# Second attention: the order of ScalarE and VectorE work around a projection, two slots of the schedule, and the place of a load

## The chip, the cores and the metric

The kernel runs on one core of one Trainium2 chip. The metric is the device time of one launch in microseconds. Engines are called PE (TensorE), ACT (ScalarE), DVE (VectorE), POOL (GpSimd) and SP (SyncE, which here only issues transfers).

## The reference

Two transformer layers over `x` of shape (4, 512, 512), all in float32. The change lies in the attention of the second layer:

```python
qkv = x @ w_qkv                                  # (4, 512, 3*512), 16 heads of 32
q = q / sqrt(32)
scores = einsum('bqhd,bkhd->bhqk', q, k)         # causal
attn = softmax(where(causal, scores, NEG))
out = einsum('bhqk,bkhd->bqhd', attn, v).reshape(b, s, 512)
x = x + out @ w_out + mlp(x)                     # the mlp's sum is ready in DRAM by then
```

Its input is the layer-normed sum after the first layer (a grouped attention and a mixture of eight experts), which the stages before have computed.

## The kernel before

Four stages follow one another: the first attention with the routing, the experts, the mlp of the second layer, and `second_attention`. Matrix products keep float32 accuracy by splitting each operand into a high part in the reduced type `float32r` and a low part that holds the rest; three products (high high, high low, low high) are summed in PSUM.

`second_attention` works on 64 heads (4 batches of 16) in 16 groups of four. It is software-pipelined: each engine runs a loop over steps `s`, and step `s` holds the scores of head `s`, the transposes of the probabilities of head `s-1`, and the product with the values of head `s-2`. Causal masking makes the 4 x 4 tiles of a head triangular: the scores come in rows of tiles 3, 2, 0 and 1 with 512, 384, 128 and 256 columns. Per head:

- PE (`scores`, lines 2137 and 2140) writes the rows into two PSUM banks, `s_ps`; rows 3 and 1 use one bank, so row 1 waits for the exponent of row 3. The next head's rows 2 and 0 wait for all four exponents.
- DVE (`maximum`, line 2024) takes each row's negated maximum, ACT (`exponent`, line 1950) its exponents.
- PE (`transposes`, line 2147) turns the probabilities into `t_ps`, first four tiles (512 columns, part 0), then six (768 columns, part 1). ACT copies them as the high part (`t_hi`, `pt_hi`, line 1958), DVE subtracts to get the low part (`t_lo`, `pt_lo`, line 2029). The part-1 transposes of head `s-1` go into the columns that `t_lo(s-2, 1)` reads, so they wait for it.
- PE (`values`, line 2156) multiplies both parts with a strip of values (`v_strip`).

Beside these there are jobs, placed by the table `SLOT` in places A to D of a step; all engines follow the same table. `("q", g)` and `("k", g)` are projections for group `g` (12 matmuls of 512 columns, line 2123), `("v", b, t)` are the value rows, `("rows", ...)` and `("back", ...)` transpose the output (four transposes each, line 2101), `("out", b, t)` is the output projection. They share two PSUM banks, `pj`, in turns. On PE, place A lies behind the scores of rows 3, 2 and 0, B behind the first transposes, and C and D at the end of the step. A q or k job needs a high half from ACT (`high`, line 1936), a low half from DVE (`low`, line 2006), and then SP's `move`: it stores both halves to DRAM (line 1891), waits for that, and loads them back in three transfers as a stack for the scores (line 1898), each group into one of two buffers. The first scores of a group wait for the stacks of q and of k. ACT and DVE handle a C job of step `s-1` in step `s`: ACT behind the exponents of rows 3, 2 and 0, DVE behind the maxima of rows 3, 2 and 0 and ahead of `t_lo(s-2, 1)`.

The transposed input of a batch (`x2t_hi`, `x2t_lo`, 1 MB each, line 1882) lies in one buffer. The next batch's is loaded when the last k projection of the batch, group 3, 7 or 11, has been made. All of the stage's loads and stores go through SP's queue in the order of the table.

Of the kernel before, what the change touches and what calls it, by code (L numbers as in the profile page):

```python
# [14 lines left out]
BATCH, SEQ, D = 4, 512, 512  # L15
# [57 lines left out]
def build(nc, x, wq, bq, wk, bk, wv, bv, wo, bo, w_gate, w1, w3, w2, w_qkv, w_out, w_fc, w_proj, cos, sin, out):  # L73
# [1700 lines left out]
    def second_attention(W):  # L1774
        NH = BATCH * D // HD
        GROUPS = NH // HPG
        PER = GROUPS // BATCH
# [36 lines left out]
        SLOT = {}  # L1814
        for g in range(GROUPS):
            if g:
                SLOT[(4 * g - 4, "C")] = ("q", g, 0)
                SLOT[(4 * g - 3, "C")] = ("k", g, 0)
            SLOT[(4 * g + 4, "B")] = ("rows", 2 * g, 0)
            SLOT[(4 * g + 6, "B")] = ("rows", 2 * g + 1, 0)  # L1820
            SLOT[(4 * g + 7, "A")] = ("back", g, 0)
        for b in range(BATCH):
            end_ = 16 * b + 19
            last_ = b == BATCH - 1
            for t, at in enumerate(((end_, "C"), (end_ + 1, "A"), (end_ + 1, "C") if last_ else (end_ + 2, "A"),
                                    (end_ + 2, "A") if last_ else (end_ + 3, "A"))):
                SLOT[at] = ("out", b, t)
            if b:
                for t, at in enumerate(((-4, "A"), (-3, "A"), (-2, "C"), (-1, "A"))):
                    spot = (16 * b + at[0], at[1])  # L1830
                    SLOT[spot if spot not in SLOT else (spot[0], "D")] = ("v", b, t)
        number = {}
# [47 lines left out]
        def load_xt(eng, b):  # L1880
            for t, src in zip(xt, xt1_d):
                eng.dma_start(t[:].bitcast(F32).rearrange("p k n -> p (k n)"), src[b]).then_inc(xt_in, 16)
# [5 lines left out]
        def sp(eng):  # L1888
            def move(w, g):
                freed(eng, (w, g, 0))  # L1890
                eng.dma_start(moved[w][g], plain[w][:].bitcast(F32)).then_inc(moved_out[w], 16)
                if g:
                    eng.wait_ge(stack_in[w], 48 * g)
                if g >= 2:
                    eng.wait_ge(s_done, 3 * HPG * (g - 1))
                eng.wait_ge(moved_out[w], 16 * (g + 1))
                for n, s_ in enumerate(STACK[w]):
                    eng.dma_start(stack[w][n * HD:(n + 1) * HD, g % 2].bitcast(F32),
                                  moved[w][g][:, s_, :].rearrange("(j d) n -> d j n", d=HD)).then_inc(stack_in[w], 16)

            def handle(job):
                what, g, t = job
                if what in "qk":
                    move(what, g)
                    if what == "k" and g % PER == PER - 1 and g + 1 < GROUPS:
                        made(eng, job)
                        load_xt(eng, g // PER + 1)
                elif what == "out":
                    n = RT * g + t
                    freed(eng, job)  # L1910
                    eng.dma_start(dst_t[n], res[:, n % 2, :]).then_inc(stored[n % 2], 16)
                    if n + 2 < NT:
                        eng.wait_ge(stored[n % 2], 16 * (n // 2 + 1))
                        load_res(eng, n + 2)

            load_res(eng, 0)
            load_res(eng, 1)
            for job in LEAD:
                handle(job)
            for s in range(LAST):  # L1920
                for place in "ABCD":
                    if (s, place) in SLOT:
                        handle(SLOT[(s, place)])
            for q in range(2):
                eng.wait_ge(stored[q], 16 * NT // 2)
# [4 lines left out]
        def act(eng):  # L1930
            def high(job):
                w, g, _ = job
                made(eng, job)
                if g:
                    eng.wait_ge(moved_out[w], 16 * g)
                nc.scalar.activation(plain[w][:, 0, :], bank(job), ACT.Copy, scale=SCALE if w == "q" else 1.0).then_inc(qh_done, 1)

            def strip_hi(g):
                freed(eng, ("v", g // PER, RT - 1))
                freed(eng, ("v", g // PER, RT - 2))  # L1940
                if g >= 2:
                    eng.wait_ge(pv_done, HPG * (g - 1))
                for pair in range(2):
                    last = nc.scalar.copy(strip_of(g, pair, 0), v_of(g, pair))
                last.then_inc(vh_done, 1)

            def exponent(s, i):
                q, (g, j) = s % 2, divmod(s, HPG)
                eng.wait_ge(max_done, RT * s + {3: 1, 2: 3, 0: 3, 1: 4}[i])
                nc.scalar.activation(pr[:, q, P_AT[i]:P_AT[i] + WIDTH[i]], s_of(s, i), ACT.Exp, bias=nmax[:, q, i:i + 1],  # L1950
                                     accum_out=rsum[:, g % 2, i, j:j + 1]).then_inc(exp_done, 1)

            def t_hi(m, part):
                eng.wait_ge(t_done, 2 * m + part + 1)
                if m >= 2:
                    eng.wait_ge(pv_done, m - 1)
                c = slice(0, SEQ) if part == 0 else slice(SEQ, TRI)
                nc.scalar.copy(pth[:, m % 2, c], t_ps[:, c]).then_inc(th_done, 1)  # L1958

            def job_at(s, place):  # L1960
                job = SLOT.get((s, place))
                if job is None:
                    return
                what, g, t = job
                if what in "qk":
                    high(job)
                elif what == "back":
                    made(eng, job)
                    if g >= PER:
                        made(eng, ("out", g // PER - 1, RT - 1))  # L1970
                    nc.scalar.copy(oth[:, g % PER, :], bank(job)).then_inc(oh_done, 1)

            high(("q", 0, 0))
            high(("k", 0, 0))
            strip_hi(0)
            for s in range(LAST):
                if s >= 4 and s % 2 == 0 and (s - 4) // 2 < NH // 2:
                    p = (s - 4) // 2
                    eng.wait_ge(pv_done, 2 * p + 2)
                    if p:  # L1980
                        made(eng, ("rows", p - 1, 0))
                    nc.scalar.copy(oraw[:], o_ps[:]).then_inc(oraw_done, 1)
                if s < NH:
                    if s >= 2:
                        eng.wait_ge(t_done, 2 * (s - 1))
                    if s % HPG == 0 and s >= 2 * HPG:
                        eng.wait_ge(rinv_done, s // 2 - 2)
                    exponent(s, 3)
                    exponent(s, 2)
                    exponent(s, 0)  # L1990
                job_at(s - 1, "C")
                job_at(s, "A")
                if 0 <= s - 1 < NH:
                    t_hi(s - 1, 0)
                if s < NH:
                    exponent(s, 1)
                if 0 <= s - 1 < NH:
                    t_hi(s - 1, 1)
                if strips_at(s) is not None:
                    strip_hi(strips_at(s))  # L2000

        def dve(eng):
# [19 lines left out]
            def maximum(s, i):  # L2022
                eng.wait_ge(s_done, 3 * s + {3: 1, 2: 2, 0: 2, 1: 3}[i])
                eng.tensor_reduce(nmax[:, s % 2, i:i + 1], s_of(s, i), AX, ALU.max, negate=True).then_inc(max_done, 1)  # L2024

            def t_lo(m, part):
                eng.wait_ge(th_done, 2 * m + part + 1)
                c = slice(0, SEQ) if part == 0 else slice(SEQ, TRI)
                eng.tensor_tensor(ptl[:, m % 2, c], t_ps[:, c], pth[:, m % 2, c].bitcast(F32), ALU.subtract).then_inc(tl_done, 1)  # L2029
# [39 lines left out]
                v_copy(("v", 0, t))  # L2069
            strip_lo(0)  # L2070
            for s in range(LAST):
                if s < NH:
                    maximum(s, 3)
                    maximum(s, 2)
                    maximum(s, 0)
                job_at(s - 1, "C")
                job_at(s - 1, "D")
                if 0 <= s - 2 < NH:
                    t_lo(s - 2, 1)
                job_at(s, "A")  # L2080
                if s < NH:
                    maximum(s, 1)
                if 0 <= s - 1 < NH:
                    t_lo(s - 1, 0)
                job_at(s, "B")
                if strips_at(s) is not None:
                    strip_lo(strips_at(s))
# [194 lines left out]
```

## Time and profile before

| | us |
|---|---|
| median of 3 runs | 1719.1 (1715.98 to 1722.13) |
| the profiled execution | 1714.37 |
| its span | 1712.3 |
| PE busy | 1506.1 (88%) |
| DVE busy | 982.5 (57%) |
| ACT busy | 784.2 (46%) |

The span is the time between the first and the last instruction of the profiled execution. The shares are means over four stages with different limits: PE's busy tenths are 9 through the experts' stage in the middle, and 7 to 8 in the last third, which holds the second attention. The profile also gives PE's granted clock in tenths of full speed, and for an engine's idle time what ended it.

### The profile page before, as it was taken

How to read it: one execution, taken by the hardware profiler on the slowest of the kernel's cores; microseconds unless marked ns; L12 is line 12 of the kernel's file. 1: busy time of each engine (PE TensorE's matmuls, PEld its weight loads, DVE VectorE, ACT ScalarE, POOL GpSimd, SP SyncE). 2: the span in 40 equal slices, each digit the busy share in tenths (PEclk: the TensorE clock that was granted, in tenths of full speed). 3: DMA queues.
4: the chain of work that ended last, by engine and by line, in shares of the span. 5: the costliest groups of instructions: out<-in, count | busy, mean ns of one | idle time of the engine just before them, and what ended most of it. 6: DMA issues, size and time to landing. Idle time of an engine off the chain costs nothing.

```text
span 1712.3 us, 25443 instructions
## 1 busy us (share of the span) xinstructions
PE 1506.1 (88%) x9236; PEld 1305.9 (76%) x9236; DVE 982.5 (57%) x1427; ACT 784.2 (46%) x1380; POOL 317.3 (19%) x341
## 2 busy tenths in 40 slices
PE   5789898899999999999996889968778887978987
PEld 4667697799999999999995667756666666756765
DVE  6677355476666666566654555424545545655564
ACT  3366354344444443544443444524535544544463
POOL 7605310463445330000001221000000000000000
PEclk9989899899999999999998999987889989989999
DMA  6825488576665766566653444333332432432431
GB/s 204 254 66 167 146 281 292 189 234 228 233 230 201 243 229 206 200 228 214 206 198 111 148 172 171 123 98 92 92 112 68 117 125 79 124 117 74 114 108 37
DMA packets 169019, 279.67 MB, mean 163 GB/s; under 512 B 10737, under 2 KB 94193, under 8 KB 166898
## 3 DMA queue, kind: packets, MB, share of 16 engines
q1 hardware_dynamic: 153954, 235.19, 42.8%
q0 software_dynamic: 9552, 33.04, 5.6%
q10 hardware_dynamic: 5440, 10.49, 1.6%
q8 instruction: 43, 0.70, 0.2%
q14 instruction: 30, 0.25, 0.1%
HBM read 218.38 MB, written 60.29 MB: 163 GB/s over the span
## 4 chain that ended last, share of the span: by engine, by line
PE 63%; DVE 14%; DMA 8%; ACT 8%; issue 5%; SPq 1%; POOL 0%; ACTq 0%; DVEq 0%; POOLq 0%
PE up L1442 24%; PE y_ps L1459 12%; PE pj_l L2123 9%; PE t_ps_l L2147 3%; PE o_ps_l L2156 3%; DVE nmax_l L2024 3%; ACT p_l L1950 3%; DMA x<-r_d 2%; DVE pt_lo_l L2029 2%; PE mlp_ps L1753 2%; PE hid_ps L1737 2%; PE pj_l L989 2%; DMA w_raw<-in_L_ffn_w 2%; DMA x2t_lo<-xt_lo 2%; DVE w_lo L1371 2%
## 5 line engine op out<-in xcount | busy, mean ns | idle before, releaser
L1442 PE MATMUL up<-xs_hi,w_hi 128*128 128x256 f32 x1280 | 359.8, 281 | 10.6 <-DVE w_lo L1371 7.7
L1442 PE MATMUL up<-xs_lo,w_hi 128*128 128x256 f32 x1280 | 358.6, 280 | 0.0
L1442 PE MATMUL up<-xs_hi,w_lo 128*128 128x256 f32 x1280 | 358.5, 280 | 0.0
L1371 DVE TENSOR_TENSOR w_lo<-w_raw,w_hi 128x3072 fp32r<-128x3072 f32 x80 | 271.3, 3392 | 121.7 <-ACT w_hi L1315 121.1
L1442 PEld LDWEIGHTS up<-xs_hi,w_hi 128*128 128x128 f32 x1280 | 242.2, 189 | 17.8 <-DVE w_lo L1371 10.3
L1442 PEld LDWEIGHTS up<-xs_lo,w_hi 128*128 128x128 f32 x1280 | 242.0, 189 | 2.8
L1442 PEld LDWEIGHTS up<-xs_hi,w_lo 128*128 128x128 f32 x1280 | 242.0, 189 | 0.0
L1950 ACT ACTIVATE p_l<-s_ps_l,nmax_l 128x512 f32<-128x512 f32 (+3 forms) x256 | 132.9, 525 | 224.4 <-DVE nmax_l L2024 217.6
L1315 ACT CAST w_hi<-w_raw 128x3072 fp32r<-128x3072 f32 x80 | 221.5, 2769 | 29.9 <-DMA w_raw<-in_L_ffn_w 16.5
L2024 DVE TENSOR_REDUCE nmax_l<-s_ps_l 128x1 f32<-128x512 f32 (+3 forms) x256 | 113.7, 483 | 147.0 <-PE s_ps_l L2140 146.7
L2147 PE MATMUL t_ps_l<-ident,p_l 128*128 128x128 f32 x640 | 101.8, 294 | 61.0 <-DVE pt_lo_l L2029 60.9
L1336 ACT ACTIVATE silu<-up 128x512 f32<-128x512 f32 x80 | 48.0, 600 | 220.0 <-PE up L1442 220.0
L2147 PEld LDWEIGHTS t_ps_l<-ident,p_l 128*128 128x128 f32 x640 | 77.6, 150 | 69.7 <-DVE pt_lo_l L2029 66.4
L1459 PE MATMUL y_ps<-w_hi,h_hi 128*128 128x512 f32 x320 | 128.9, 403 | 0.0
L1459 PE MATMUL y_ps<-w_hi,h_lo 128*128 128x512 f32 x320 | 127.0, 397 | 0.0
L1459 PE MATMUL y_ps<-w_lo,h_hi 128*128 128x512 f32 x320 | 127.0, 397 | 0.0
L1958 ACT CAST pt_hi_l<-t_ps_l 128x512 fp32r<-128x512 f32 (+1 forms) x128 | 89.2, 697 | 40.0 <-PE t_ps_l L2147 39.4
L2029 DVE TENSOR_TENSOR pt_lo_l<-t_ps_l,pt_hi_l 128x512 fp32r<-128x512 f32 (+1 forms) x128 | 104.2, 814 | 3.9 <-ACT pt_hi_l L1958 3.9
L2156 PE MATMUL o_ps_l<-pt_hi_l,v_strip 128*128 128x512 f32 (+3 forms) x256 | 98.4, 395 | 0.6 <-DVE pt_lo_l L2029 0.6
L1396 DVE TENSOR_TENSOR h<-silu,up 128x512 f32<-128x512 f32 x80 | 54.6, 683 | 75.8 <-ACT silu L1336 75.8
L2137 PE MATMUL s_ps_l<-k_stack,q_stack 96*128 96x512 f32 (+3 forms) x256 | 76.4, 369 | 21.9 <-issue 8.7
L2156 PE MATMUL o_ps_l<-pt_lo_l,v_strip 128*128 128x512 f32 (+3 forms) x256 | 83.0, 349 | 0.0
(302 smaller groups left out, 2979.0 us busy)
## 6 DMA issues: line engine op xcount, KB each, us to landing
w_raw<-in_L_ffn_w SPq DMA_DIRECT2D x240, 512.0 KB, 5.2
q_stack<-q_moved SPq DMA_DIRECT2D x60, 256.0 KB, 4.2
k_stack<-k_moved SPq DMA_DIRECT2D x60, 256.0 KB, 4.2
q_moved<-q_hi_lo SPq DMA_DIRECT2D x20, 512.0 KB, 2.6
k_moved<-k_hi_lo SPq DMA_DIRECT2D x20, 512.0 KB, 2.6
y_d<-y_rows ACTq DMA_DIRECT2D x20, 512.0 KB, 3.4
xin<-in_L_attn_x SPq DMA_DIRECT2D x4, 1024.0 KB, 6.5
xn_d<-xin SPq DMA_DIRECT2D x4, 1024.0 KB, 4.7
```

What stands on the lines that cost most here:

```text
L1315: nc.scalar.copy(whi[s][:], raw[:, r, :]).then_inc(whi_done, 1)
L1371: eng.tensor_tensor(wlo[s][:], raw[:, r, :], whi[s][:].bitcast(F32), ALU.subtract).then_inc(wlo_done, 1)
L1442: last = eng.matmul(up_ps[q][n][:, j * SLOTS:(j + 1) * SLOTS], w[s][:, at], v[:, k, :], start=(step == 0), stop=(step == 3 * KC - 1))
L1459: last = eng.matmul(y_ps[:, h, :], v[:, q, at], w[c][:, wat], start=(c == 0 and step == 0), stop=(c == CH - 1 and step == 3 * CSUB - 1))
L1950: nc.scalar.activation(pr[:, q, P_AT[i]:P_AT[i] + WIDTH[i]], s_of(s, i), ACT.Exp, bias=nmax[:, q, i:i + 1], accum_out=rsum[:, g % 2, i, j: ...
L1958: nc.scalar.copy(pth[:, m % 2, c], t_ps[:, c]).then_inc(th_done, 1)
L2024: eng.tensor_reduce(nmax[:, s % 2, i:i + 1], s_of(s, i), AX, ALU.max, negate=True).then_inc(max_done, 1)
L2029: eng.tensor_tensor(ptl[:, m % 2, c], t_ps[:, c], pth[:, m % 2, c].bitcast(F32), ALU.subtract).then_inc(tl_done, 1)
L2123: last = eng.matmul(o, a, b_, start=(n == 0), stop=(n == len(terms) - 1))
L2137: eng.matmul(s_of(s, i), stack["q"][:, g % 2, j, i * P:(i + 1) * P], stack["k"][:, g % 2, j, 0:WIDTH[i]], start=(i == tiles[0]), stop=False)
L2147: last = eng.transpose(t_ps[:, at:at + P], pr[:, m % 2, P_AT[i] + k * P:P_AT[i] + (k + 1) * P], ident[:])
L2156: last = eng.matmul(o_ps[:, k * P:SEQ], strip[:, g % 2, k, pair, 64 * jj:64 * jj + P], part[:, m % 2, c], start=(jj == 0 and k == 0 and pa ...
```

## The change

In the table, q and k of the groups with `g % 4` equal to 0 or 3 come one step earlier, and the last two value jobs of a batch go from (14, "C") and (15, "D") to (14, "A") and (14, "C"), counted from 16 steps before the batch. In SP's queue the load of the next input is issued ahead of k's move. On ACT, a C job is handled ahead of the exponents of rows 3, 2 and 0. On DVE, where the step before held a C or D job, `t_lo(s-2, 1)` comes ahead of the maxima; elsewhere the order stays.

```diff
             if g:
-                SLOT[(4 * g - 4, "C")] = ("q", g, 0)
-                SLOT[(4 * g - 3, "C")] = ("k", g, 0)
+                at = 4 * g - (4 if g % PER in (1, 2) else 5)
+                SLOT[(at, "C")] = ("q", g, 0)
+                SLOT[(at + 1, "C")] = ("k", g, 0)
...
             if b:
-                for t, at in enumerate(((-4, "A"), (-3, "A"), (-2, "C"), (-1, "A"))):
+                for t, at in enumerate(((-4, "A"), (-3, "A"), (-2, "A"), (-2, "C"))):
                     spot = (16 * b + at[0], at[1])
                     SLOT[spot if spot not in SLOT else (spot[0], "D")] = ("v", b, t)
...
                 what, g, t = job
                 if what in "qk":
-                    move(what, g)
                     if what == "k" and g % PER == PER - 1 and g + 1 < GROUPS:
                         made(eng, job)
                         load_xt(eng, g // PER + 1)
+                    move(what, g)
...
                     if s % HPG == 0 and s >= 2 * HPG:
                         eng.wait_ge(rinv_done, s // 2 - 2)
+                job_at(s - 1, "C")
+                if s < NH:
                     exponent(s, 3)
                     exponent(s, 2)
                     exponent(s, 0)
-                job_at(s - 1, "C")
                 job_at(s, "A")
...
             for s in range(LAST):
+                late = (s - 1, "C") in SLOT or (s - 1, "D") in SLOT
+                if late and 0 <= s - 2 < NH:
+                    t_lo(s - 2, 1)
                 if s < NH:
                     maximum(s, 3)
                     maximum(s, 2)
                     maximum(s, 0)
+                if not late and 0 <= s - 2 < NH:
+                    t_lo(s - 2, 1)
                 job_at(s - 1, "C")
                 job_at(s - 1, "D")
-                if 0 <= s - 2 < NH:
-                    t_lo(s - 2, 1)
                 job_at(s, "A")
```

## Rows read from the trace of the kernel before

**Rows 1.** The page: the span, and the chain of waits by engine.
```profile
span 1712.3 us, 25443 instructions
...
PE 63%; DVE 14%; DMA 8%; ACT 8%; issue 5%; SPq 1%; POOL 0%; ACTq 0%; DVEq 0%; POOLq 0%
```

**Rows 2.** Busy time and clock of the stretch that holds the head loop.
```profile
core 0: us, PE busy (x) PEld busy (x) DVE busy (x) ACT busy (x) POOL busy (x), PEclk, DMA share, GB/s
...
1152.39:1677.99 525.60, 434.49 (x2374) 354.83 (x2374) 285.43 (x562) 263.51 (x732) 0.00 (x0) 0.90 0.34 100
```

**Rows 3.** Groups by line: busy, mean ns of one, idle before, releaser.
```profile
L2147 PE MATMUL t_ps_l<-ident,p_l 128*128 128x128 f32 x640 | 101.8, 294 | 61.0 <-DVE pt_lo_l L2029 60.9
```

**Rows 4.** Timeline of step 9: start, us, engine, line, [idle before, releaser].
```profile
1219.16 0.39 PE L2137 MATMUL s_ps_l<-k_stack,q_stack 96*128 96x512 f32 x1
...
1219.66 1.35 DVE L2024 TENSOR_REDUCE nmax_l<-s_ps_l 128x1 f32<-128x512 f32 x3 [2.10 <-PE s_ps_l L2140]
...
1221.28 0.38 PE L2137 MATMUL s_ps_l<-k_stack,q_stack 96*128 96x256 f32 x1 [0.33 <-ACT p_l L1950]
...
1222.02 0.60 ACT L1936 ACTIVATE q_hi_lo<-pj_l 128x512 fp32r<-128x512 f32 x1
...
1222.65 0.69 DVE L2006 SCALAR_TENSOR_TENSOR q_hi_lo<-pj_l,q_hi_lo 128x512 fp32r<-128x512 f32 x1 [1.64 <-ACT q_hi_lo L1936]
1223.26 0.95 DVE L2029 TENSOR_TENSOR pt_lo_l<-t_ps_l,pt_hi_l 128x768 fp32r<-128x768 f32 x1
...
1224.26 0.87 PE L2147 MATMUL t_ps_l<-ident,p_l 128*128 128x128 f32 x6 [2.53 <-DVE pt_lo_l L2029]
```

**Rows 5.** Timeline of the end of step 8, ACT.
```profile
1215.95 0.82 ACT L1958 CAST pt_hi_l<-t_ps_l 128x768 fp32r<-128x768 f32 x1
```

**Rows 6.** Timeline: part-1 transposes behind a late low part.
```profile
1171.55 1.54 PE L2147 MATMUL t_ps_l<-ident,p_l 128*128 128x128 f32 x6 [2.53 <-DVE pt_lo_l L2029]
...
1282.88 0.87 PE L2147 MATMUL t_ps_l<-ident,p_l 128*128 128x128 f32 x6 [0.79 <-DVE pt_lo_l L2029]
...
1656.45 0.90 PE L2147 MATMUL t_ps_l<-ident,p_l 128*128 128x128 f32 x3 [2.53 <-DVE pt_lo_l L2029]
```

**Rows 7.** Busy time and clock of steps 8, 9, 57, 58 and 61.
```profile
1212.06:1219.16 7.10, 6.93 (x42) 5.71 (x42) 4.37 (x10) 4.53 (x13) 0.00 (x0) 1.00 0.00 0
1219.16:1230.12 10.96, 8.10 (x38) 6.32 (x37) 3.84 (x7) 4.61 (x12) 0.00 (x0) 0.84 0.37 114
1642.00:1651.35 9.35, 6.48 (x38) 5.13 (x37) 3.83 (x7) 4.60 (x12) 0.00 (x0) 1.00 0.27 97
1651.35:1659.29 7.94, 5.41 (x30) 4.63 (x29) 4.93 (x10) 4.47 (x13) 0.00 (x0) 0.77 0.41 119
...
1668.85:1673.69 4.84, 3.78 (x28) 2.96 (x26) 4.15 (x9) 3.35 (x11) 0.00 (x0) 1.00 0.00 0
```

**Rows 8.** Timeline: the first scores of two groups.
```profile
1179.97 0.47 PE L2137 MATMUL s_ps_l<-k_stack,q_stack 96*128 96x512 f32 x1 [0.54 <-issue]
...
1634.90 0.47 PE L2137 MATMUL s_ps_l<-k_stack,q_stack 96*128 96x512 f32 x1 [1.24 <-issue]
```

**Rows 9.** Timeline of SP's queue around the first input load, and its users.
```profile
1234.34 0.34 SPq L1891 DMA_DIRECT2D k_moved<-k_hi_lo  x1
...
1237.05 2.28 SPq L1898 DMA_DIRECT2D k_stack<-k_moved  x3
...
1239.38 1.23 SPq L1882 DMA_DIRECT2D x2t_hi<-xt_hi  x1
...
1248.95 0.76 PE L2123 MATMUL pj_l<-w_hi,x2t_hi 128*128 128x512 f32 x1 [3.83 <-DMA x2t_lo<-xt_lo]
...
1533.11 0.76 PE L2123 MATMUL pj_l<-w_hi,x2t_hi 128*128 128x512 f32 x1 [4.65 <-DMA x2t_lo<-xt_lo]
```

**Rows 10.** Timeline of step 10, DVE: the strip's low halves.
```profile
1237.70 0.76 DVE L2019 TENSOR_TENSOR v_strip<-v_rows,v_strip 128x256 fp32r<-128x256 f32 x2 [0.37 <-ACT v_strip L1944]
```

**Rows 11.** The chain of waits at the stage's start: start, us, what.
```profile
1139.67 7.00 DMA k_moved<-k_hi_lo
...
1147.51 4.75 DMA k_stack<-k_moved
```

## The prediction

> **What bounds the kernel now.** I read four views. The page first: the profiled execution takes 1714.4 us around a span of 1712.3 us, 4.7 us under the median of the runs (1719.1 us), and TensorE (PE) holds 63% of the chain of waits [rows 1]. The change lies in the last stage, the second attention, so everything else stays. Its head loop, from the scores of head 0 to those of head 63, is one stretch of 525.6 us with PE busy 434.5 us and a mean granted clock of 0.90 [rows 2]. So PE is the bound, and it idles there for 91 us. The groups by line say for what: 61.0 us of idle time stand in front of the transposes of line 2147, 60.9 of them released by VectorE's (DVE's) `pt_lo` of line 2029 [rows 3].
>
> The timeline of one head step shows why. Step 9 follows the q projection of slot (8, "C"). Its scores start at 1219.16; DVE takes three maxima; ScalarE (ACT) takes the exponents 3, 2, 0, and only behind them, at 1222.02, the high half `q_hi_lo`, though the projection was finished before the scores began. DVE stands 1.64 us waiting for that half, then writes the low half, then `t_lo(7, 1)`, the 768-wide `pt_lo` at 1223.26; PE has waited 2.53 us for it when it goes on at 1224.26 [rows 4]. That 768-wide subtraction needed nothing of step 9: its input, the 768-wide `pt_hi` of the step before, started at 1215.95 and took 0.82 us [rows 5].
>
> **Part 1: ACT takes the high half ahead of the exponents, DVE takes `t_lo(s-2, 1)` ahead of the maxima when a C or D job preceded.** PE makes the projection (12 matmuls) before the scores of the next head, and DVE was idle 2.10 us before its maxima [rows 4], so the high half (0.60 us) and the late `t_lo` (0.95 us) both fall into time in which ACT and DVE wait. They cost nothing there; if the cover were gone, `t_lo` would put 0.95 us before the maxima. What goes is the wait at the transposes. It stands 20 times in the loop at 2.53 us, first at 1171.55, last at 1656.45, each time in a step after a q or k job without an A job: 20 x 2.53 = 50.6 us. It stands six more times at 0.78 to 0.80 us in the steps after a value projection (1282.88 is the first), 4.7 us [rows 6]. With `t_lo` done, PE meets in such a step only the 0.33 us at the scores of tile 1, which it waits today as well [rows 4]. Next in line is then ACT's exponents against the next head: a plain step with no job lasts 4.84 us with PE busy 3.78 [rows 7], and a shortened step after a k job would take about 4.9, after a q job with a k job at its end 9.35 - 2.53 = 6.8. Both are not under that chain. As bounds: each stall may leave up to the 1.06 us that PE idles in the plain step, so part 1 gives between 20 x 1.47 = 29 and 51 us for the long stalls; I take 50.6, since the order of the three engines, walked through for step 9 with the durations of rows 4, leaves PE at line 2147 waiting for nothing.
>
> **Part 2: q and k of the groups 3, 4, 7, 8, 11, 12, 15 one step earlier, and the last two value jobs of a batch with them.** The number of projections stays, each as long as now. Two things come of it. First, PE now idles at the first scores of seven groups, 0.50 to 2.38 us and 8.7 in sum, which the profile calls "issue" (0.54 at 1179.97 and 1.24 at 1634.90 are the first and the last) [rows 8]. I read them as the wait for `k_stack`: k's low half is written 4.2 us into the step after the job, its store to DRAM is issued at 1234.34, the three stack loads at 1237.05 [rows 9], and the last of them lands some 5 us later, so 12.3 us after the job. Part 1 brings the low half forward by 1.6 us, to 10.7 us, and the early slots give a third step between job and use. The remaining group of two short plain steps is group 1 (steps 2 and 3, 4.9 + 4.8 = 9.7 us, some 1 us too few; today 0.54): I take 0.6 us as what is left of the 8.7, between 0 and 8.7. Second, the shorter steps bring the exponents nearer to each other. In steps that hold a `rows` job and a strip and no A job (eight of them: 6, 10, 18, 26, 34, 42, 50, 58) DVE becomes the tight one: 4.93 us busy in step 58 [rows 7] and 0.76 for the strip's low halves [rows 10], of which 0.95 moves ahead of the step, makes 4.7 us; with 0.5 us until the scores are there and the waits for ACT between, it ends about 6.2 us in, when the next maxima are due at 5.4. I charge 8 x 0.8 = 6.4 us, between 0 and 8 x 1.5 = 12.
>
> **Part 3: the load of the next input ahead of k's moves.** Today the two loads of the input (1 MB each) are issued at 1239.38 behind the k moves of group 3, and PE waits 3.83 us until 1248.95 for them at the first value job [rows 9]; it does so at three batch changes, 3.83, 4.04 and 4.65 (the last at 1533.11 [rows 9]), 12.5 us. Now SP issues them as soon as k is made, one step earlier, and ahead of k's store with its wait. From issue to use they need 9.6 us (1239.38 to 1248.95); the first user becomes q in slot (11, "C"), about 14 us after k is made (4.9 + 5.1 and most of step 11). The 12.5 us go, bounds 0 and 12.5. The price: on SP's queue k's store (0.5 MB) and its three stack loads stand behind 2 MB. The trace has the same case once, at the start of the stage: the store of k, issued at 1139.67 behind the three stack loads of q, landed after 7.00 us [rows 11], where the usual one takes 2.7 (1234.34 to 1237.05). Queued strictly, k's store lands 9.6 + 2.4 = 12.0 us after k is made (2.4 is a quarter of the 9.6), and the stack 5.6 us later (1146.67 to 1152.26 [rows 11]), at 17.6. The group's first scores come after steps 9, 10 and 11, 4.9 + 4.3 + 0.8 + 7.1 = 17.1. I charge 3 x 0.6 = 1.8 us; if the transfers share the engines evenly it is 0, and if the stack loads are slowed as k's store was (4.3 us more), 3 x 4.9 = 15.
>
> The trace shows that late store, 7.00 us [rows 11]. The Trainium skill (DMA: Bandwidth & Descriptors, Queues, rings and completion order) says that transfers from SP use one ring on each DMA engine and that its descriptors are consumed in ring order, which speaks against putting a large load ahead of small urgent moves. By that rule the stack is ready at 17.6 us and the charge stands; without it, at 10.7 us, the charge would be nothing.
>
> **The clock.** PE's granted clock falls to half (1.2 GHz) in short stretches that follow such stalls. Step 9 lasted 10.96 us at a mean grant of 0.84; step 57, with the same work and the same stall, 9.35 us at 1.00 [rows 7]. Steps 9, 17, 25, 33 and 41 (10.84 to 10.97) together are 7.9 us over five of 9.35. I count these 8 us as gained with the stalls, between 0 and 23: the loop's 0.90 means 20% of it at half clock, 105 us, a loss of at most 52, and 23 is about what is left in the other steps after stalls.
>
> **Sum.** 50.6 + 4.7 + 8.7 + 12.5 + 8.0 = 84.5 gained; 0.6 + 6.4 + 1.8 = 8.8 charged; net 75.7 us. Against its own time 1714.4 - 75.7 = 1638.7; carried to the median, 1719.1 - 75.7 = 1643 us.
>
> **Rivals.**
> - *The stall moves instead of going.* With `pt_lo` early, the chain scores, maximum, exponent, next scores binds at once, and DVE's steps run late. For it: DVE's maxima are already what ACT waits for, and the plain step idles PE for 1.06 of 4.84 us [rows 7]. Against: a step with a job and no low half before it runs with PE busy 6.93 of 7.10 us [rows 7]. The long stalls give 29 us, DVE charges 12, the rest as in the sum without the clock's 8: 29 + 4.7 + 8.7 + 12.5 - 0.6 - 12 - 1.8 = 40.5, so 1679 us.
> - *k's moves starve behind the input.* Three group starts wait 4.9 us each instead of 0.6: 75.7 - 13 = 63, 1656 us. For it the 7.00 us store; against it three steps of slack.
> - *The clock turns against it (slower).* PE works denser, and the grant of 1.2 GHz spreads over the loop. The place is the head loop, about 450 us long after the change; each microsecond at half clock costs up to half of one, so it takes 152 us more of low clock than today's 105 to eat 75.7: it decides from a mean grant of about 0.71 (257 of 450 us low). At 0.69 it gives about 1724. For it: the 0.77 in step 58. Against: the two densest rows have 1.00 and the low stretches follow idle ones [rows 7].
> - *The change doesn't do what it says.* If `t_lo` placed first waits for ACT's `pt_hi`, it holds back the maxima as long as it used to hold back the transposes, and the time stays at 1717 to 1719. Against: `pt_hi` ended 2.9 us before the maxima's input was ready [rows 4, 5].
>
> **How the numbers follow.** My forecast (a net gain of 53 to 96 us) gets 0.63, the moved stall 0.21, starved moves 0.08, the clock 0.04, no effect 0.04. The likeliest case alone spans 1623 to 1666. The range must leave out at most 2 in 10, so it takes in the starved moves and most of the moved stall: 1624 to 1677. Faster by over 0.3% (5 us, about what a measurement of this kernel can tell from none): 0.63 + 0.21 + 0.08 = 0.92; within it 0.04; slower 0.04.
>
> **What would show it.** In the changed profile: idle before the transposes of line 2147 under 10 us instead of 61; the high half of q and k on ACT before the scores' exponents and DVE no longer idle 1.64 us before each low half; no wait of PE for `x2t_lo`; "issue" before the first scores of a group near nothing, but perhaps a wait for `k_stack` at heads 12, 28 and 44; the loop near 450 us. A large idle of PE for the exponents at the next scores would speak for the moved stall, a mean clock under 0.8 for the third rival. I would be wrong above all if the exponents, not `pt_lo`, set the step.

## The result, and the profile after

The changed kernel takes 1616.5 us (median of 4 runs, 1613.4 to 1622.4) against 1717.7 us for the kernel before, measured beside it: a ratio of 0.9411, 95% interval 0.9378 to 0.9445, 101 us less. The forecast was 1643 us with a range of 1624 to 1677, so the direction was right and the gain, 75.7 us, was too small; the time lies under the low end.

The page of the changed kernel: the span, busy time by engine, and the chain of waits by engine (against [rows 1]).

```profile
span 1615.2 us, 25421 instructions
PE 1471.9 (91%) x9236; PEld 1278.8 (79%) x9236; DVE 986.1 (61%) x1427; ACT 781.7 (48%) x1380; POOL 316.2 (20%) x341
...
PE 69%; DVE 12%; ACT 8%; DMA 6%; issue 4%; POOL 1%; SPq 0%; ACTq 0%; DVEq 0%; POOLq 0%
```

The number of PE instructions is the same (9236), yet PE's busy time fell by 34 us, from 1506.1 to 1471.9. The table of the head loop says where. Here are the stretch of the whole loop in the changed kernel, and its steps 5, 9 and 57: start and end, length, busy us of PE, weight loads, DVE, ACT, POOL, then PE's granted clock, the DMA share and GB/s.

```profile
1158.92:1582.05 423.13, 392.44 (x2373) 320.85 (x2374) 289.18 (x562) 261.21 (x732) 0.00 (x0) 0.99 0.43 124
...
1192.41:1198.98 6.57, 6.29 (x38) 5.07 (x37) 4.02 (x7) 4.41 (x12) 0.00 (x0) 1.00 0.23 87
1218.02:1221.83 3.81, 3.54 (x26) 2.79 (x25) 2.76 (x6) 3.19 (x11) 0.00 (x0) 1.00 1.03 237
1554.47:1558.29 3.82, 3.54 (x27) 2.80 (x25) 2.77 (x6) 3.19 (x11) 0.00 (x0) 1.00 0.44 114
```

The loop went from 525.6 us [rows 2] to 423.1, 102.5 us less; the rest of the span grew by 5.4 us. Two terms make up the 102.5: PE's idle time fell from 91.1 (525.6 - 434.5) to 30.7 us, 60.4 less; and PE's busy time fell from 434.5 to 392.4 us, 42.1 less, for the same matmuls, with the mean granted clock up from 0.90 to 0.99.

What PE still waits for in the loop: engine, line, what it waited for, us in total, times, longest.

```profile
PE s_ps_l L2142 <- ACT p_l L1951: 16.0, 28, 1.9
PE pj_l L2106 <- DVE o_rows_l L2057: 5.3, 11, 0.8
PE s_ps_l L2142 <- issue: 5.1, 4, 2.7
...
PE t_ps_l L2152 <- DVE pt_lo_l L2031: 2.8, 14, 0.2
```

The wait of [rows 3] is 2.8 us in the loop where it had been 60.0, and no wait for `x2t_lo` is left. New in size is the wait for the exponents, 16.0 us where it was 8.4.

A step after a k job, step 57, on the timeline. The same work on ACT and DVE can be compared with [rows 4], which is a step after a q job.

```profile
1554.47 0.39 PE L2142 MATMUL s_ps_l<-k_stack,q_stack 96*128 96x512 f32 x1
...
1554.72 0.60 ACT L1937 ACTIVATE k_hi_lo<-pj_l 128x512 fp32r<-128x512 f32 x1 [2.25 <-issue]
...
1554.97 1.35 DVE L2026 TENSOR_REDUCE nmax_l<-s_ps_l 128x1 f32<-128x512 f32 x3 [0.85 <-PE s_ps_l L2145]
...
1556.24 0.68 DVE L2008 SCALAR_TENSOR_TENSOR k_hi_lo<-pj_l,k_hi_lo 128x512 fp32r<-128x512 f32 x1
...
1556.53 0.38 PE L2142 MATMUL s_ps_l<-k_stack,q_stack 96*128 96x256 f32 x1 [0.28 <-ACT p_l L1951]
...
1556.82 0.82 PE L2152 MATMUL t_ps_l<-ident,p_l 128*128 128x128 f32 x6
```

The high half runs before the first maximum is there, DVE goes from the maxima into the low half without a wait, and the second transposes follow the scores of tile 1 at once. Both covers named in the prediction held: ACT idled 2.25 us before the high half, and DVE still idled 0.85 us before the maxima with the late low part done.

### The profile page after: what moved, and what is told of

Same layout as the page of the kernel before. It is cut to its first block, busy times and chain, and to the rows that moved or that the text cites. A ratio compares the mean times of both kernels' runs of the same rounds, so it can differ in the third digit from the quotient of the medians.

```text
span 1615.2 us, 25421 instructions
## 1 busy us (share of the span) xinstructions
PE 1471.9 (91%) x9236; PEld 1278.8 (79%) x9236; DVE 986.1 (61%) x1427; ACT 781.7 (48%) x1380; POOL 316.2 (20%) x341
## 4 chain that ended last, share of the span: by engine, by line
PE 69%; DVE 12%; ACT 8%; DMA 6%; issue 4%; POOL 1%; SPq 0%; ACTq 0%; DVEq 0%; POOLq 0%
PE up L1442 25%; PE y_ps L1459 12%; PE pj_l L2128 10%; PE o_ps_l L2161 3%; PE mlp_ps L1753 3%; ACT p_l L1951 3%; PE t_ps_l L2152 3%; PE hid_ps L1737 2%; DVE nmax_l L2026 2%; DMA x<-r_d 2%; PE pj_l L989 2%; DVE w_lo L1371 2%; DMA w_raw<-in_L_ffn_w 2%; PE s_ps_l L2142 1%; ACT w_hi L1315 1%
## 5 line engine op out<-in xcount | busy, mean ns | idle before, releaser
L2152 PE MATMUL t_ps_l<-ident,p_l 128*128 128x128 f32 x640 | 92.9, 276 | 4.3 <-DVE pt_lo_l L2031 3.8
L2142 PE MATMUL s_ps_l<-k_stack,q_stack 96*128 96x512 f32 (+3 forms) x256 | 71.8, 349 | 25.7 <-ACT p_l L1951 16.0
L2161 PE MATMUL o_ps_l<-pt_hi_l,v_strip 128*128 128x512 f32 (+3 forms) x256 | 89.9, 364 | 0.6 <-DVE pt_lo_l L2031 0.6
L2142 PEld LDWEIGHTS s_ps_l<-k_stack,q_stack 96*128 96x128 f32 x256 | 44.5, 194 | 44.6 <-ACT p_l L1951 30.5
L2152 PEld LDWEIGHTS t_ps_l<-ident,p_l 128*128 128x128 f32 x640 | 72.2, 142 | 9.5 <-DVE pt_lo_l L2031 6.1
## 6 DMA issues: line engine op xcount, KB each, us to landing
w_raw<-in_L_ffn_w SPq DMA_DIRECT2D x240, 512.0 KB, 4.7
q_moved<-q_hi_lo SPq DMA_DIRECT2D x20, 512.0 KB, 2.6
k_moved<-k_hi_lo SPq DMA_DIRECT2D x20, 512.0 KB, 4.1
y_d<-y_rows ACTq DMA_DIRECT2D x20, 512.0 KB, 3.5
```

Source lines behind the costliest of these rows:

```text
L2142: eng.matmul(s_of(s, i), stack["q"][:, g % 2, j, i * P:(i + 1) * P], stack["k"][:, g % 2, j, 0:WIDTH[i]], start=(i == tiles[0]), stop=False)
L2152: last = eng.transpose(t_ps[:, at:at + P], pr[:, m % 2, P_AT[i] + k * P:P_AT[i] + (k + 1) * P], ident[:])
L2161: last = eng.matmul(o_ps[:, k * P:SEQ], strip[:, g % 2, k, pair, 64 * jj:64 * jj + P], part[:, m % 2, c], start=(jj == 0 and k == 0 and pa ...
```

## The experiments

All times are medians; "loop" is the stretch from the first scores of head 0 to those of head 63 in the profiled execution, "clock" the mean granted clock in it. Each ratio is taken to the kernel before as it was measured beside that kernel; its median was between 1717.7 and 1723.6 us. So kernels of different rows are compared by their ratios and loops; a difference of 5 us between two medians can come from that alone.

| kernel | median us | ratio to before (95%) | loop us | PE busy | PE idle | clock |
|---|---|---|---|---|---|---|
| before | 1717.7 to 1723.6 | 1 | 525.6 | 434.5 | 91.1 | 0.90 |
| changed | 1616.5 | 0.941 (0.938 to 0.945) | 423.1 | 392.4 | 30.7 | 0.99 |
| order alone (e1) | 1648.3 | 0.957 (0.951 to 0.963) | 454.7 | 403.8 | 50.9 | 0.95 |
| ACT's order alone (e5) | 1661.3 | 0.964 (0.960 to 0.969) | 468.4 | 404.8 | 63.5 | 0.97 |
| DVE's order alone (e6) | 1673.3 | 0.973 (0.969 to 0.977) | 477.0 | 415.4 | 61.5 | 0.94 |
| table and load alone (e2) | 1680.3 | 0.975 (0.969 to 0.981) | 487.7 | 419.7 | 68.0 | 0.94 |
| changed, load put back (e4) | 1629.2 | 0.944 (0.939 to 0.949) | 435.7 | 398.1 | 37.5 | 0.97 |
| before, stalls filled (e3) | 1703.9 | 0.989 (0.983 to 0.994) | 512.0 | 457.7 | 54.2 | 0.96 |
| changed, long idle put in (e8) | 1671.0 | 0.970 (0.965 to 0.976) | 481.1 | 419.0 | 62.1 | 0.93 |
| changed, short idle put in (e9) | 1635.7 | 0.948 (0.944 to 0.953) | 443.8 | 397.6 | 46.2 | 0.98 |
| changed, two moves more (e10, e12) | 1616.4, 1612.7 | 0.938, 0.937 | 416.8, 418.8 | 391.3, 391.5 | 25.5, 27.3 | 0.99 |

**The order alone.** The diff's hunks in `act` and `dve`, nothing else.

```diff
+                job_at(s - 1, "C")
+                if s < NH:
                     exponent(s, 3)
                     exponent(s, 2)
                     exponent(s, 0)
-                job_at(s - 1, "C")
...
+                if late and 0 <= s - 2 < NH:
+                    t_lo(s - 2, 1)
                 if s < NH:
                     maximum(s, 3)
...
```

> Only the new order on ScalarE and VectorE; the table of slots and the place of the input load stay as before. Theory A (the long stalls at the transposes held PE idle, and these idle stretches also brought the half clock on): the 20 stalls of 2.53 us go, mean clock of the head loop from 0.90 to 0.96 or more, PE's busy time there from 434 to about 405 us; the waits for the stacks (8.7 us before) grow to 15 to 20, since k keeps two short steps, and the input waits stay at 12 us. Net gain 70 to 80 us, about 1640 us. Rival B (the clock's part came from the earlier slots and the earlier load, which fill the batch changes): the stalls go but the clock stays near 0.92, gain about 50 us, about 1667. Rival C (the parts need each other: without the early slots the group starts wait as long as the transposes did): gain under 30 us.

What PE waited for in its loop, with the loop's row:

```profile
1153.08:1607.78 454.70, 403.81 (x2373) 328.79 (x2374) 289.50 (x562) 261.19 (x732) 0.00 (x0) 0.95 0.39 115
...
PE s_ps_l L2141 <- issue: 15.6, 9, 3.2
PE s_ps_l L2141 <- ACT p_l L1950: 13.0, 24, 1.9
PE pj_l L2127 <- DMA x2t_lo<-xt_lo: 11.6, 3, 4.4
```

The loop is 70.9 us shorter, of the 102.5 us of the whole change. PE's busy time fell by 30.7 us to 403.8, where theory A expected 405, at a clock of 0.95, just under its 0.96; the gain was 75 us, as it said. Rivals B and C fall. The waits for the stacks nearly doubled, 8.7 to 15.6 us, as steps got shorter than k's way through DRAM.

**The table and the load alone.**

```diff
-                SLOT[(4 * g - 4, "C")] = ("q", g, 0)
-                SLOT[(4 * g - 3, "C")] = ("k", g, 0)
+                at = 4 * g - (4 if g % PER in (1, 2) else 5)
...
-                    move(what, g)
                     if what == "k" and g % PER == PER - 1 and g + 1 < GROUPS:
...
+                    move(what, g)
```

> Only the table of slots and the load ahead of k's moves; the order on ScalarE and VectorE stays as before. Theory A: the 20 stalls of 2.53 us stay, the clock stays near 0.90 to 0.92, the input waits (12.5 us) and most of the stack waits (8.7 us) go: gain 15 to 25 us, about 1698 us. Rival B: the clock rises to 0.96 or more and the gain is 40 us or more. Rival C: little of either, under 8 us.

A miss: 43 us gained where theory A said 15 to 25. The loop fell by 37.9 us:

```profile
1153.36:1641.08 487.72, 419.74 (x2374) 343.40 (x2374) 285.84 (x562) 263.34 (x732) 0.00 (x0) 0.94 0.37 107
...
PE t_ps_l L2148 <- DVE pt_lo_l L2030: 50.4, 40, 2.5
```

The input wait is gone and the "issue" wait is down to 0.7 us, which is the idle time expected. Beyond it the wait for `pt_lo` fell from 60.0 to 50.4, since 17 stalls of 2.53 us are left of 20, and PE's busy time fell by 14.8 us. The batch changes show it best. This is step 12, in the kernel before and here:

```profile
1244.17:1259.37 15.20, 11.37 (x54) 9.29 (x54) 5.02 (x10) 3.56 (x11) 0.00 (x0) 0.78 0.22 90
...
1247.56:1257.19 9.63, 9.43 (x55) 7.69 (x53) 5.57 (x11) 4.03 (x11) 0.00 (x0) 1.00 0.30 94
```

Before, PE idled 1.73 us ahead of this step and 3.83 us in it, and its work ran at 0.78; without the two waits it ran at 1.00 and took 1.9 us less. Steps 28 and 44 went from 0.79 and 0.78 to 1.00 in the same way. So the part that moves data earlier also raises the clock, by taking away idle stretches of its own. The gain of rival B's size came, but at a clock of 0.94, not 0.96, and with most stalls still there: long idle stretches outside the stalls count too. The two partial kernels add up to 70.9 + 37.9 = 108.8 us of loop, against 102.5 together: nearly independent.

**Is it the idle time that sets the clock? The stalls filled.** In the kernel before, ten matmuls with zero weights go into the wait ahead of the second transposes.

```diff
+                if 2 <= s < NH and SLOT.get((s - 1, "C"), "-")[0] in "qk" and (s, "A") not in SLOT:
+                    for _ in range(10):
+                        eng.matmul(o_ps[:], zero[:], W["v_hi"][:, 0, :], start=False, stop=False)
                 if 0 <= m < NH:
                     if m:
                         eng.wait_ge(tl_done, 2 * m)
```

> The kernel before, with ten extra matmuls of 512 columns (zero weights, added into the open accumulation of o_ps, so they add nothing) ahead of the second transposes in the 20 steps with the long stall. They take about 2.3 us at full clock, so they fit into the 2.53 us that PE waits; nothing on the waiting chain gets shorter. Theory A (idle PE brings the half clock on): the mean clock of the head loop rises from 0.90 to 0.96 or more, the real matmuls get shorter and the time falls by 15 to 35 us although 200 matmuls are added. Rival D (the clock has nothing to do with the stalls): the time stays or grows by up to 15 us, the clock stays at 0.90.

Time fell by 19 us with 200 matmuls more; that is under 2%, but the interval of the ratio (0.983 to 0.994) lies below 1. The loop, what PE waited for, and the group of added matmuls (busy us, mean ns):

```profile
1155.59:1667.56 511.97, 457.73 (x2574) 365.89 (x2574) 285.04 (x562) 264.29 (x732) 0.00 (x0) 0.96 0.35 102
...
PE t_ps_l L2149 <- DVE pt_lo_l L2031: 13.1, 48, 0.8
...
L2193 PE MATMUL o_ps_l<-w_hi,zero_l 128*128 128x512 f32 x200 | 51.4, 402 | 0.0
```

Without the 51.4 us of added matmuls PE is busy 406.3 us, 28 less than before for the same real work, at 0.96 instead of 0.90. No operand of the waiting chain came earlier. Step 9 shows it:

```profile
1220.88:1230.28 9.40, 8.90 (x49) 6.86 (x47) 3.84 (x7) 4.61 (x12) 0.00 (x0) 1.00 0.28 99
...
1225.99 0.87 PE L2149 MATMUL t_ps_l<-ident,p_l 128*128 128x128 f32 x6 [0.16 <-DVE pt_lo_l L2031]
```

The second transposes start 5.11 us after the step's first scores, where they started 5.10 us after them before (1219.16 to 1224.26 [rows 4]); yet the step takes 9.40 us instead of 10.96, at 1.00 instead of 0.84 [rows 7]. Rival D falls.

**The reverse: idle put back into the changed kernel.** A GpSimd memset that PE has to wait for, in the 17 steps after a q or k job without an A job.

```diff
+            for n, s in enumerate(HELD):
+                if n:
+                    eng.wait_ge(held, n)
+                eng.wait_ge(s_done, 3 * s + 3)
+                eng.memset(idle[:], 0.0).then_inc(held, 1)
...
+                if s in HELD:
+                    eng.wait_ge(held, HELD.index(s) + 1)
```

> The changed kernel with an idle stretch put back: in the 17 head steps that follow a q or k job and hold no A job, PE waits ahead of the second transposes for a GpSimd memset of 128x2560 (about 2.4 us) that starts when the scores of tile 1 are done. No work is added to PE, ScalarE or VectorE. Theory A (the idle stretches bring the half clock on): 17 x 2.5 = 43 us of idle come back and besides them PE's busy time in the head loop grows from 392 to 415 or more, the clock falls from 0.99 to 0.94 or less; about 1617 + 43 + 22 = 1682 us. Rival D (the clock is set by something else in the old order): PE's busy time stays within 5 us of 392, about 1658 us.

```profile
1152.39:1633.46 481.07, 419.00 (x2374) 346.00 (x2374) 290.61 (x562) 265.00 (x732) 37.94 (x17) 0.93 0.38 109
...
PE t_ps_l L2160 <- POOL idle_l L1937: 41.2, 17, 2.8
```

PE waits 41.2 us in 17 places (2.4 us each), and besides it is busy for 26.6 us more: 392.4 to 419.0, at 0.93. That is 0.65 us of slower matmuls for each us of these waits. Some of the other waits went when the new ones came (the "issue" waits and most of those for the output rows), so PE's idle time grew by 31.4 us in all, and the time came to 1671 us where 1682 was expected. The busy time and the clock are those of theory A, and rival D falls again.

> The same with a memset of 128x1152 (about 1.1 us) in the same 17 places. Theory A with a part that grows with the gap: 17 x 1.2 = 20 us of idle and PE's busy time up by about 10 us, about 1647 us. If short gaps leave the clock alone: PE's busy time within 4 us of 392, about 1637 us. Rival D: as the latter.

```profile
1156.92:1600.74 443.82, 397.59 (x2373) 324.46 (x2374) 289.85 (x562) 264.33 (x732) 17.99 (x17) 0.98 0.41 118
...
PE t_ps_l L2160 <- POOL idle_l L1937: 21.3, 17, 1.6
```

With 1.25 us each PE's busy time grew by 5.2 us, 0.24 us for each us of these waits, at 0.98; its idle time grew by 15.5 us in all. The expectation of theory A (10 us more) was too high and that of an untouched clock (under 4) slightly too low. Half the wait in the same places costs a fifth of the clock's loss: the second half of a stall is the dear one here.

**The engines' parts by themselves.** ACT's hunk alone, then DVE's hunk alone, each on the kernel before.

> The kernel before with ScalarE's part alone: the high half of q and k ahead of the exponents, VectorE's order as before (the low half, then the late 768-wide low part). Theory: VectorE no longer waits 1.64 us for the high half, so the late low part ends 1.6 us earlier and PE's stall falls from 2.53 to about 0.9 us, 20 x 1.6 = 33 us; the gaps shorten and the clock rises to 0.94 or more, another 15 us; about 1672 us. Rival (the late low part has to come ahead of the maxima, else nothing is won): gain under 15 us.

> The kernel before with VectorE's part alone: the late 768-wide low part ahead of the maxima, ScalarE's order as before. Theory: the late low part no longer holds the second transposes, so the 20 stalls of 2.53 us go almost whole, and the clock rises as with ScalarE's part; VectorE still waits 1.64 us for the high half, which holds the maximum of tile 1 and with it the next exponents: loop between 455 and 475 us, about 1655 us. Rival (both engines' parts are needed): gain under 30 us.

ACT alone gives 62 us and DVE alone 50, the two together 75: each does most of the work, since they shorten one chain. After ACT's part a stall of 0.86 us instead of 2.53 is left in each of the 20 places, and the clock is already at 0.97:

```profile
1171.97 0.88 PE L2148 MATMUL t_ps_l<-ident,p_l 128*128 128x128 f32 x6 [0.86 <-DVE pt_lo_l L2030]
```

Here are the loops of ACT's part and of DVE's part, with the largest wait of the second:

```profile
1154.45:1622.82 468.37, 404.83 (x2374) 328.07 (x2374) 283.89 (x562) 266.99 (x732) 0.00 (x0) 0.97 0.38 112
...
1156.10:1633.06 476.96, 415.43 (x2373) 337.88 (x2374) 288.32 (x562) 260.99 (x732) 0.00 (x0) 0.94 0.37 110
...
PE s_ps_l L2140 <- ACT p_l L1950: 21.8, 32, 2.0
```

The 1.67 us that went is ACT's share of the stall, as expected (1.6), and the gain of 62 us was larger than the expected 48 (33 and 15). Its rival (under 15 us) falls. DVE's part alone takes the stall away altogether, but DVE still waits for the high half and holds back the maximum of tile 1; the wait for exponents rises to 21.8 us and the loop is 477.0 us (455 to 475 expected), and the time 1673 us where about 1655 was said. Its rival (under 30 us) falls too.

The two also say which idle time costs clock. PE idles 63.5 us in the first loop and 61.5 in the second, yet its busy time is 404.8 us in the first and 415.4 in the second. In the first, 3 waits last 2 us or more, 12.1 us in sum, and none of the 20 steps with a stall of 0.86 us shows a lowered clock; in the second 9 waits do, 26.6 us in sum. So the sum of the idle time does not decide by itself: here too it is the long waits that cost.

**The load put back behind k's move** in the changed kernel.

```diff
+                    move(what, g)
                     if what == "k" and g % PER == PER - 1 and g + 1 < GROUPS:
                         made(eng, job)
                         load_xt(eng, g // PER + 1)
-                    move(what, g)
```

> The changed kernel with the input load put back behind k's move. Theory: the three waits of PE for the stack of k at heads 12, 28 and 44 (0.97, 1.04, 0.38 us in the changed kernel) go, because k's store no longer stands behind 2 MB; in exchange the input lands later, some 16 us after k is made where the first q needs it after about 14: up to 2 us of wait at three batch changes. Net 0 to 5 us slower than the changed kernel, 1617 to 1622. Rival (the load ahead of the move is what removed the 12.5 us): 10 us or more slower, about 1629.

The loop is 12.5 us longer than the changed kernel's, as the rival said. By the times this is less clear: the ratios are 0.944 (0.939 to 0.949) and 0.941 (0.938 to 0.945), 5 us apart with intervals that overlap. The waits decide. SP's queue and PE's wait at the first batch change:

```profile
1219.83 0.34 SPq L1892 DMA_DIRECT2D k_moved<-k_hi_lo  x1
...
1222.76 1.47 SPq L1899 DMA_DIRECT2D k_stack<-k_moved  x3
1224.28 0.42 SPq L1883 DMA_DIRECT2D x2t_hi<-xt_hi  x1
...
1235.27 0.70 PE L2128 MATMUL pj_l<-x2t_hi,w_hi 128*128 128x512 f32 x1 [4.18 <-DMA x2t_lo<-xt_lo]
```

The load starts 6.1 us later than in the changed kernel and takes 11.0 us to its user, and PE waits 4.18, 3.29 and 3.50 us for it, 11.0 in sum; I had allowed up to 2 each. The theory's other half held: "issue" at heads 12, 28 and 44 is gone. The loop's 12.5 us are 6.8 us more of idle and 5.7 us more of busy PE (392.4 to 398.1, at 0.97). So without the early load the early slots would have left the input wait almost as it was. Against the order alone (454.7 us of loop) the early slots thus give 19.0 us, and the place of the load another 12.5.

**What the load costs k, and a version that avoids it.** In the changed kernel k's store stands behind the load:

```profile
1218.21 0.35 SPq L1883 DMA_DIRECT2D x2t_hi<-xt_hi  x1
1218.60 0.43 SPq L1883 DMA_DIRECT2D x2t_lo<-xt_lo  x1
1220.49 0.33 SPq L1892 DMA_DIRECT2D k_moved<-k_hi_lo  x1
1229.73 1.30 SPq L1899 DMA_DIRECT2D k_stack<-k_moved  x3
...
1235.46 0.47 PE L2142 MATMUL s_ps_l<-k_stack,q_stack 96*128 96x512 f32 x1 [0.97 <-issue]
```

It is 9.2 us from the store's issue to the stack loads instead of 2.7 [rows 9], and the group's first scores wait 0.97 us. The next kernel issues `x2t_lo` behind k's store, and takes q and k of group 1 in slots (0, "A") and (0, "C").

```diff
-                SLOT[(at, "C")] = ("q", g, 0)
-                SLOT[(at + 1, "C")] = ("k", g, 0)
+                SLOT[(at, "C") if g > 1 else (0, "A")] = ("q", g, 0)
+                SLOT[(at + 1, "C") if g > 1 else (0, "C")] = ("k", g, 0)
...
                 eng.dma_start(moved[w][g], plain[w][:].bitcast(F32)).then_inc(moved_out[w], 16)
+                if split:
+                    load_xt(eng, g // PER + 1, 1)
```

> The changed kernel with two further moves: q and k of group 1 in slots (0, A) and (0, C), and the second half of the input load (x2t_lo) issued behind k's store instead of ahead of it. Theory (the issue waits at the first scores of groups 1, 4, 8, 12, 2.72, 0.97, 1.04 and 0.38 us, are waits for k's stack): they go, 5 us, and nothing else changes: about 1612 us. Rival (they are something else, or the DMA engines share their time so that the order of issue does not matter): they stay, 1617 us.

```profile
1212.83 0.35 SPq L1883 DMA_DIRECT2D x2t_hi<-xt_hi  x1
1215.12 0.34 SPq L1892 DMA_DIRECT2D k_moved<-k_hi_lo  x1
1215.49 0.44 SPq L1883 DMA_DIRECT2D x2t_lo<-xt_lo  x1
1221.82 2.00 SPq L1901 DMA_DIRECT2D k_stack<-k_moved  x3
```

K's store takes 6.7 us, the "issue" waits fall from 5.1 to 0.5 us, and the loop to 416.8 us. These waits are thus waits for k's stack. The time does not decide between theory and rival: the median is 1616.4 us where they said 1612 and 1617, the ratio 0.938 where the changed kernel's is 0.941, with intervals that overlap. Both kernels were measured again beside each other.

> The changed kernel itself, on the same chip as the next one, to compare the two: about 1616 us, ratio 0.941.

> The changed kernel with group 1's slots earlier and the input load split around k's store, again: by its head loop (416.8 against 423.1 us) it should be 5 to 6 us, 0.3%, faster than the changed kernel beside it. Rival: the difference of the loops does not show in the time, the two medians agree within 2 us.

1617.0 us (ratio 0.9396, 0.9367 to 0.9425) against 1612.7 us (0.9368, 0.9340 to 0.9396), with loops of 422.7 and 418.8 us. The loop is 4 to 6 us shorter in both pairs of profiles. In this pair the medians differ by 4 us, and each of the six times of the new version (1605.6 to 1614.4) lies under each of the five of the changed kernel (1615.7 to 1620.1); but the first medians, 1616.4 and 1616.5, were equal, and the intervals of the two ratios overlap. That this version is faster is likely and not settled; in its second profile PE waits 1.5 us for `x2t_lo`, which is now issued later.

The second profile of the changed kernel also shows how much these waits vary in one and the same kernel. At the start of group 1:

```profile
1184.25 0.47 PE L2142 MATMUL s_ps_l<-k_stack,q_stack 96*128 96x512 f32 x1 [2.72 <-issue]
...
1182.39 0.47 PE L2142 MATMUL s_ps_l<-k_stack,q_stack 96*128 96x512 f32 x1 [0.65 <-issue]
```

In sum the "issue" waits are 3.1 us in it where they were 5.1 in the first, and k's store behind 2 MB takes 8.5 us instead of 9.2.

## Why the prediction was right or wrong

- **Part 1, the stalls.** Forecast 50.6 + 4.7 = 55.3 us; the wait for `pt_lo` fell by 57.2. Right, cover included. The two engines' parts, 62 and 50 us by themselves, confirm the chain. The step after a k job is shorter than said: 3.82 us, where 4.9 was taken from a plain step. I had read the 1.06 us of idle in the plain step as the chain's floor. PE idles only 0.28 us in this step; the likely reason, which no run isolates, is that with the late low part out of the way the maximum of tile 1 and the next exponents come sooner.
- **Part 2, the stacks.** Forecast 8.7 less 0.6 left, and 1.8 for heads 12, 28 and 44. Left are 5.1: 0.97 + 1.04 + 0.38 = 2.4 at those heads, near the 1.8, but 2.72 at group 1, where I had 0.6. That one figure is not stable: it was 0.65 in the second profile of the same kernel and 0.67 with the load put back. K's store of group 1 took 4.3 us in the first (issued 1174.19, stack loads 1178.51) and 3.7 us in the second, instead of 2.7; it now follows q's stack loads by 3 us.
- **Part 2, the charge on DVE.** 6.4 us were charged for eight steps. In the steps behind them (7, 11, 19 and so on to 59) PE waits 0.52 us for the exponents, 4.2 in sum, and 4.6 us for the output rows: 8.7 us, where it had waited 0.9. So the charge was too small by a fifth there. It also left places out: PE now waits 0.80 us for the exponents at heads 16, 32 and 48, behind the short step that the moved value jobs leave, and 1.87 us in step 3. All in all the waits for exponents grew by 7.6 us and those for output rows by 4.6, 12.2 together, at the charge's upper bound.
- **Part 3, the load.** 12.5 us of waiting went, as forecast, and came back as 11.0 with the load put back. The queueing behind it was priced rightly: the stack was to be ready 17.6 us after k was made, and PE went on 17.4 us after (1218.02 to 1235.46; 16.7 in the second profile). From store to stack loads it took 9.2 us behind 2 MB and 6.7 behind 1 MB. The Trainium skill (DMA: Bandwidth & Descriptors, Queues, rings and completion order) states that each DMA engine takes the descriptors of one ring in their order; these two figures agree with it.
- **The clock: the step that failed.** The term "8 us, between 0 and 23" was 42, outside its own bounds. Idle terms and charges net 67.7 forecast, 60.4 measured, so all of the error and more lies here: 34 us too little, and by luck 7 us too much in the other terms hid a part of it. The mechanism was the right one, as the filled stalls and the idle put back show, but I priced it from one kind of step (five of 10.9 us against one of 9.35) and took what was left by eye. The low clock had also fallen into the first step (where it stays, at 0.60 in the changed kernel), the batch changes, the start of a group behind a wait for its stack, and steps after k jobs. These are steps 0, 24 and 50 of the kernel before; step 12, a batch change, stands above:

```profile
1152.39:1160.62 8.23, 7.41 (x19) 5.47 (x20) 1.87 (x4) 2.36 (x8) 0.00 (x0) 0.50 0.00 0
...
1354.64:1362.81 8.17, 8.17 (x42) 7.07 (x42) 4.33 (x9) 3.42 (x10) 0.00 (x0) 0.79 0.12 32
1586.48:1594.42 7.94, 5.41 (x31) 4.63 (x29) 4.93 (x10) 4.47 (x13) 0.00 (x0) 0.77 0.41 120
```

The numbers for a better estimate stood in [rows 2]: 20% of 525.6 us at half clock is 105 us; PE is busy for 83% of the loop, and work at half clock takes double, so 105 x 0.83 / 2 = 43 us could come back. With 42 in the place of 8 the forecast would have been 1609 us.
- **The rivals.** The moved stall did not come: 16.0 us of waits for exponents is all there is of it. Nor did the clock turn against denser work; it went to 0.99. (Its price at 0.69 was added up wrongly: 62% of 450 us low is 279, 174 more than today's 105, and at half a microsecond each that gives 1730 us, not 1724.)

Not explained: the loop's gain is 102.5 us and the span's 97.1. The loop starts between 1151.2 and 1158.9 us in the thirteen profiles, whatever the edit, and at 1158.92 in the changed kernel's against 1152.39 before. The stages ahead have the same code; in them PE's busy time was 1056.3 us at a clock of 0.95 against 1047.3 at 0.96. The changed kernel with two further moves began its loop at 1151.18 in its second profile, so this looks like scatter of the stages ahead; its cause stays open.

## What to carry to other kernels

Where PE runs at less than full clock, price a removed stall twice: the idle itself, and the slowed work that follows it. An estimate of the second is the length of the stretch, times the share of it at the low clock, times PE's busy share, times half; it is one row of the profile. It gave 43 us here for 42 measured. For the long idle put back it gives 29 us at 0.93 less 4 at 0.99, 25 us for 26.6 measured. It is no upper bound, since the grant is rounded and the busy share at the low clock can differ from the mean. And weigh long waits more than short ones of the same sum. When a projection's two halves go to two engines, put each where its engine waits for PE anyway, ahead of the critical chain's next step and not behind it.

## What the runs showed of the hardware

The size of the clock's answer to short stalls was not expected. A loop of 526 us with twenty stalls of 2.5 us, and a few longer waits, had a mean grant of 0.90. Filling the twenty with matmuls on zeros raised it to 0.96 and made the kernel 19 us faster. Putting 17 waits of 2.4 us into the changed kernel cost 26.6 us of slower matmuls for 41.2 us of waiting, while 17 of 1.25 us cost 5.2 for 21.3; and twenty stalls of 0.86 us left the clock of their steps alone. From its issue to the stack loads that wait for it, a store of 0.5 MB took 2.7 us on a quiet queue, 6.7 behind 1 MB, and 9.2 and 8.5 in two profiles behind 2 MB issued some 2 us ahead of it on the same engine.
